# Output projection with tokens on partitions, a norm without its forward transposes, and the gated feed-forward merged into the blocks' loop

**Trace summary.** The page is one execution under the profiler, slowest core; times in us unless marked ns, Lnnn a source line. Parts: engine busy times, 40 slices in busy tenths (PEclk is TensorE's granted clock), DMA queues, the critical chain, the costliest instruction groups (busy, mean ns, idle before and its releaser), DMA issues. The chain is left out here.

```text
span 1284.0 us, 19315 instructions
## 1 busy us (share of the span) xinstructions
PE 1189.2 (93%) x5225; PEld 721.5 (56%) x5225; DVE 992.8 (77%) x3345; ACT 829.9 (65%) x1342; POOL 693.0 (54%) x848
## 2 busy tenths in 40 slices
PE   6999979958999999999999999999999997669967
PEld 5888854423545545545555455554554554548867
DVE  6999955546888888888888888888888877866446
ACT  2444432247788887887878878888788775535335
POOL 4887840224555545455555454554545576657775
PEclk9999989969999999999999999999999999679669
DMA  2000000040000200200200200200200020326553
GB/s 92 2 1 2 2 26 1 0 156 1 1 1 3 89 1 1 91 0 1 91 1 1 91 1 1 91 1 1 96 1 1 1 72 12 59 72 200 165 179 94
DMA packets 41881, 54.52 MB, mean 42 GB/s; under 512 B 13573, under 2 KB 31463, under 8 KB 41776
## 3 DMA queue, kind: packets, MB, share of 16 engines
q1 hardware_dynamic: 34608, 41.49, 10.3%
q0 software_dynamic: 7168, 11.81, 3.2%
HBM read 39.37 MB, written 24.66 MB: 50 GB/s over the span
## 5 line engine op out<-in xcount | busy, mean ns | idle before, releaser
L754 PE MATMUL bank<-xt,wf 128*128 128x512 f32 x512 | 241.0, 593 | 1.5 <-ACT c_second L957 1.5
L957 ACT ACTIVATE c_second<-bank,wf 128x512 f32<-128x512 f32 x256 | 175.5, 687 | 96.0 <-PE bank L754 82.6
L829 PE MATMUL bank<-c_second,wf 128*128 128x512 f32 x512 | 230.2, 592 | 0.0
L453 DVE TENSOR_SCALAR c_third<-bank,c_ln_mv,c_ln_rstd 128x128 f32<-128x128 f32 x512 | 174.6, 403 | 18.4 <-POOL c_ln_rstd L446 15.3
L433 DVE BATCH_NORM_STATS2 c_ln_st<-bank 128x6 f32<-128x128 f32 x512 | 113.9, 285 | 74.6 <-PE bank L426 74.6
L829 PEld LDWEIGHTS bank<-c_second,wf 128*128 128x128 f32 x512 | 97.0, 190 | 120.5 <-issue 120.5
L754 PEld LDWEIGHTS bank<-xt,wf 128*128 128x128 f32 x512 | 92.1, 190 | 94.0 <-issue 93.2
L446 POOL TENSOR_TENSOR c_ln_rstd<-c_ln_var,mhalf 128x4 f32<-128x4 f32 x128 | 132.3, 1033 | 10.0
L1379 POOL TENSOR_TENSOR c_first<-c_first 128x512 f32<-128x512 f32 x64 | 81.0, 1265 | 101.6 <-ACT c_first L989 101.6
L1396 POOL TENSOR_TENSOR c_third<-c_third,xt 128x512 f32<-128x512 f32 x64 | 81.9, 1280 | 75.5 <-ACT c_third L1011 75.5
L1404 POOL TENSOR_TENSOR c_third<-c_third,xt 128x512 f32<-128x512 f32 x64 | 81.5, 1273 | 64.5 <-ACT c_third L1032 64.5
(11 more groups left out here) (223 smaller groups left out, 2523.9 us busy)
## 6 DMA issues: line engine op xcount, KB each, us to landing
contrib<-zeros SPq DMA_DIRECT2D x32, 512.0 KB, 5.0
c_first<-in_wgu SPq DMA_DIRECT2D x32, 192.0 KB
c_first<-in_wd SPq DMA_DIRECT2D x32, 96.0 KB
wf<-in_w SPq DMA_DIRECT2D x8, 258.0 KB, 2.9
wf<-in_w SPq DMA_DIRECT2D x8, 256.5 KB, 3.0
xt<-in_xt SPq DMA_DIRECT2D x8, 256.0 KB, 5.1
rows<-base SPq DMA_DIRECT2D x8, 256.0 KB, 4.9
out<-c_third SPq DMA_DIRECT2D x32, 64.0 KB, 1.8
```

Of the source, the lines that this page charges most:

```text
L453: ts = dve.tensor_scalar(L.xn[:, c % L.ring, j, :], L.fwd[:, j * D:(j + 1) * D], L.mv[:, j, 0:1], L.rstd[:, c % 2, j:j + 1], ALU.subtract, ...
L754: pe.matmul(b_h[j % 2][:], k.wf1[:, g % 2, j * P:(j + 1) * P], k.xt[:, at(c)], start=True, stop=True).then_inc(hp_done, 1)
L829: mm = pe.matmul(b_g[:], k.wf2[:, g % 2, j * D:(j + 1) * D], h[:, c % 2, j, :], start=j == 0, stop=j == NF - 1)
L957: act.activation(h[:, c % 2, j, :], b_h[j % 2][:], ACT.Gelu_apprx_tanh, bias=k.wf1[:, g % 2, FF + j:FF + j + 1]).then_inc(hg_done, 1)
```

**Old kernel.**

- time, median of 3 (range): 1286.6 us (1285.41 to 1287.77)
- the profiled execution: time, span: 1287.02 us, 1284.0 us
- busy over the span: PE, DVE, ACT, POOL: 93%, 77%, 65%, 54%
- 200 us inside the blocks (400 to 600): PE, DVE, ACT, POOL: 199.52, 168.36, 162.29, 101.33 us; granted TensorE clock 1.00
- 25 us at the seam (250 to 275): PE, DVE, ACT, POOL: 14.37, 12.26, 8.36, 7.93 us; clock 0.80
- 15 us after it (275 to 290): PE, DVE, ACT, POOL: 9.23, 8.46, 8.57, 4.53 us; clock 0.66

**Reference program.**

```python
x = _layernorm(x + _L0_ffn_ref(x, ...))        # gated feed-forward, hidden 384
x = _layernorm(x + _L1_attn_ref(x, ...))       # the eight blocks
x = _layernorm(x + _L1_ffn_ref(x, ...))        # 64 experts, top 8

# _L0_ffn_ref
gate = x @ wg.T; up = x @ wu.T; return (silu(gate) * up) @ wd.T

# _L1_attn_ref, for each of 8 blocks
residual = x
Q = fmap(x @ Wq[i] + bq[i]); K = fmap(x @ Wk[i] + bk[i])    # fmap: elu + 1
value = x @ Wv[i] + bv[i]
KV = sum over the sequence of K * value; Ksum = the same of K
V = Q * KV / (Q * Ksum + eps)
x = _ln(gelu(V @ Wo[i] + bo[i]) + residual, ln1_s[i], ln1_b[i])
residual = x
h = gelu(x @ W1[i] + b1[i])                                 # 128 -> 512
x = _ln(gelu(h @ W2[i] + b2[i]) + residual, ln2_s[i], ln2_b[i])
```

**Patch.**

- The output projection of a chunk is computed as four products of 128 tokens each, with tokens on the output's partitions. Its bias lies along the free axis now, so VectorE adds it on the way out of PSUM, and ScalarE's Gelu works on SBUF in place.
- The first norm takes its input where GpSimd wrote it, in SBUF; its forward transposes are gone. The transposes back stay.
- The residual for this comes with tokens on partitions too: the normalised values of the second norm are kept in `k.base`, and GpSimd multiplies them by the norm's scale and adds its bias, two passes of 128 x 512 for each item (blocks 1 to 7; for the first block the feed-forward's norm writes them).
- The second norm's transposes back and its eviction move to the next repetition, behind q, k and v (`A_RET`).
- `stage_b` is gone: the same loop begins four repetitions earlier and does the feed-forward's 8 chunks in repetitions -4 to 3, with tails up to 6. Gate and up share one PSUM bank each (before two each), and in repetitions 0 to 3 ScalarE loads a third activation table.
- Several semaphores are joined.

```diff
 def norm_stats(dve, k, L, n, c):
-    dve.wait_ge(L.fwd_done, n + 1)
+    dve.wait_ge(L.y_ready if L.token_major else L.fwd_done, n + 1)
     for j in range(TPC):
-        st = dve.bn_stats(L.st[:, j, :], L.fwd[:, j * D:(j + 1) * D])
+        st = dve.bn_stats(L.st[:, j, :], L.tile(c, j))
...
-def stage_b(nc, k, a):
...
+        kept = k.base[:].rearrange("p (c j) d -> p c j d", j=TPC)
+        column = lambda g, i: k.by_column[:, g % 2, i * D:(i + 1) * D].unsqueeze(1).to_broadcast([P, TPC, D])
+        L1 = Norm(nc, ctx, sem, "c_ln1", None, b_back, k.eps6, quad(part(third, 2, 2)), 2, pair(part(third, 0, 2)), token_major=True)
+        L2 = Norm(nc, ctx, sem, "c_ln2", b_fwd, b_back, k.eps6, kept, NC, pair(part(third, 4, 2)))
...
+        A_WO, A_N1, A_W1, A_W2, A_N2, A_RET = 1, 2, 3, 4, 5, 6
+        HEAD = 4
+        chunk = lambda s, lag: s + HEAD - lag if 0 <= s + HEAD - lag < NC else None
...
+            def gate_up(c, j):
+                m = NJ * c + j
+                if m >= 1:
+                    pe.wait_ge(fsilu_done, m)
+                pe.matmul(b_h[0][:], fw[:, j * P:(j + 1) * P], k.xt[:, at(c)], start=True, stop=True).then_inc(proj_done, 1)
+                if m >= 1:
+                    pe.wait_ge(fh_done, m)
+                pe.matmul(b_h[1][:], fw[:, HIDDEN + j * P:HIDDEN + (j + 1) * P], k.xt[:, at(c)], start=True, stop=True).then_inc(proj_done, 1)
...
+            def out_product(s):
...
+                    for j in range(TPC):
+                        mm = pe.matmul(b_g[:, j * D:(j + 1) * D], qz[:, c % 2, j * TILE:(j + 1) * TILE], wo_kv[:, c % 2, :], start=True, stop=True)
+                    mm.then_inc(wo_done, 1)
...
-            for s in range(FROM + ROUTE):
+            pe.wait_ge(fw_done, 1)
+            for s in range(-HEAD, FROM + ROUTE):
                 r = s - FROM
-                if i := item(s, A_N1):
-                    n, g, c = i
-                    done(pe, L2.xn_done, s, A_N2 + 1)
-                    norm_fwd(pe, k, L1, n, c)
...
+                if i := item(s, A_RET):
+                    n, g, c = i
+                    done(pe, x1_done, s, A_N1 + 1)
+                    if not item(s, A_N1 + 1):
+                        pe.wait_ge(x_ready, n)
+                    norm_back(pe, k, L2, n, c)
+                if (c := chunk(s, 3)) is not None:
...
+                    norm_back(pe, k, B, c, c)
+                if (c := chunk(s, 2)) is not None:
+                    done(pe, L2.xn_done, s, A_N2 + 1)
+                    norm_fwd(pe, k, B, c, c)
+                if (c := chunk(s, 0)) is not None:
+                    gate_up(c, 0)
...
+                if (c := chunk(s, 0)) is not None:
+                    gate_up(c, 1)
+                    out_product(s)
+                    gate_up(c, 2)
...
-                    pe.matmul(b_g[:], wo_kv[:, c % 2, :], qz[:, c % 2, :], start=True, stop=True).then_inc(wo_done, 1)
+                if chunk(s, 0) is None:
+                    out_product(s)
...
-                if i := item(s, A_N2):
-                    n, g, c = i
-                    done(pe, x1_done, s, A_N1)
-                    if not item(s, A_N1):
-                        pe.wait_ge(x_ready, NC + n)
-                    norm_back(pe, k, L2, n, c)
...
+            def out_gelu(s):
+                if i := item(s, A_WO):
+                    n, g, c = i
+                    act.wait_ge(zb_done, n + 1)
+                    act.activation(g1[:], g1[:], ACT.Gelu_apprx_tanh).then_inc(g1_done, 1)
...
+                    if c == 0 or s >= 0:
+                        act.preload_act_table_set(SILU_SET)
...
+            def out_bias(s):
+                if i := item(s, A_WO):
+                    n, g, c = i
+                    dve.wait_ge(wo_done, n + 1)
+                    done(dve, L1.y_ready, s, A_WO + 1)
+                    dve.tensor_tensor(chunks(g1), chunks(b_g[:]), column(g, 0), ALU.add).then_inc(zb_done, 1)
...
+                if (i := item(s, A_RET + 1)) and i[1] < BLOCKS - 1:
+                    n, g, c = i
+                    pool.wait_ge(res_done, 2 * n + 1)
+                    pool.tensor_tensor(kept[:, c, :, :], kept[:, c, :, :], column(g, 2), ALU.add).then_inc(res_done, 1)
...
-                    pool.tensor_tensor(L1.y[:, c % 2, :], g1[:], k.xt[:, at(c)], ALU.add).then_inc(L1.y_ready, 1)
...
+                    pool.tensor_tensor(chunks(L1.y[:, c % 2, :]), chunks(g1), kept[:, c, :, :], ALU.add).then_inc(L1.y_ready, 1)
+                if (i := item(s, A_RET)) and i[1] < BLOCKS - 1:
+                    n, g, c = i
+                    if c == 0:
+                        weights(pool, g)
+                    pool.wait_ge(L2.back_done, n + 1)
+                    pool.tensor_tensor(kept[:, c, :, :], kept[:, c, :, :], column(g, 1), ALU.mult).then_inc(res_done, 1)
```

More of the change, by code:

```diff
@@ L35 @@
 W1COLS = 3 * D + 3
-O_LN1 = D + 1
+O_LN1 = D
 O_F1 = O_LN1 + 2
@@ L401, with __init__, tile @@
 class Norm:
-    def __init__(self, nc, ctx, sem, name, fwd_bank, back_bank, eps, xn=None, ring=2, y=None):
+    def __init__(self, nc, ctx, sem, name, bank, back_bank, eps, xn, ring, y, token_major=False):
         sb = lambda n, s: ctx.enter_context(nc.sbuf_tensor(f"{name}_{n}", s, F32))
-        self.fwd, self.back, self.eps, self.ring = fwd_bank, back_bank, eps, ring
-        self.mark, self.y = sb("mark", [P, 1]), sb("y", [P, 2, CH]) if y is None else y
+        self.bank, self.back, self.eps, self.ring, self.token_major = bank, back_bank, eps, ring, token_major
+        self.mark, self.y, self.xn = sb("mark", [P, 1]), y, xn
         self.st, self.mv = sb("st", [P, TPC, 6]), sb("mv", [P, TPC, 2])
         self.var, self.rstd = sb("var", [P, TPC]), sb("rstd", [P, 2, TPC])
[L410 to L413, removed]
+        self.y_ready, self.mv_done, self.rstd_done, self.xn_done, self.back_done = (
+            sem(f"{name[2:]}_{n}") for n in ("y_ready", "mv_done", "rstd_done", "xn_done", "back_done"))
+        self.fwd_done = None if token_major else sem(f"{name[2:]}_fwd_done")
+    def tile(self, c, j):
+        cols = slice(j * D, (j + 1) * D)
+        return self.y[:, c % 2, cols] if self.token_major else self.bank[:, cols]
 def wait_older(eng, sem, n, ago):
@@ L650, in stage_cd @@
         v, fl, lo = sb("v", [P, 2, TPC, E]), sb("fl", [P, 2, TPC, E], BF16), sb("lo", [P, TPC, E], BF16)
-        hot_hi, hot_lo = sb("hot_hi", [P, 3, TPC, E * 8], BF16), sb("hot_lo", [P, 2, TPC, E * 8], BF16)
-        pay = sb("pay", [P, 2, TPC, NG * P], BF16)
+        fourth, fifth, sixth = sb("fourth", [P, 6 * CH]), sb("fifth", [P, 4 * CH]), sb("sixth", [P, 4 * CH])
+        hot_hi = fourth[:].bitcast(BF16).rearrange("p (r j w) -> p r j w", r=3, j=TPC)
+        hot_lo = fifth[:].bitcast(BF16).rearrange("p (r j w) -> p r j w", r=2, j=TPC)
+        pay = sixth[:].bitcast(BF16).rearrange("p (r j w) -> p r j w", r=2, j=TPC)
         low = sb("low", [P, NT])
@@ L655, in stage_cd @@
         mask = side[:].bitcast(BF16)[:, :, :, 2 * E:3 * E]
+        fw = side[:].rearrange("p c j w -> p (c j w)")[:, 0:3 * HIDDEN]
+        fh = fourth[:].rearrange("p (r j w) -> p r j w", r=2, j=NJ)
+        fs = pair(part(sixth, 0, 2))
+        B = Norm(nc, ctx, sem, "c_ffn", b_fwd, b_back, k.eps5, kept, NC, pair(part(fifth, 0, 2)))
+        (fw_done, proj_done, fsilu_done, fh_done, down_done, ffn_ready, copied) = map(
+            sem, "fw_done proj_done fsilu_done fh_done down_done ffn_ready copied".split())
         got_mask = got.bitcast(BF16)[:, :, 2 * (D + E):2 * (D + E) + E]
@@ L751, in w1_half @@
                     for j in (first, first + 1):
+                        if n == 0 and j == 0:
+                            pe.wait_ge(fh_done, NC * NJ)
                         if n >= 1 or j >= 2:
@@ L781, in _ @@
                         weights(pe, g)
-                    pe.wait_ge(x_ready, n + 1)
+                    if n < NC:
+                        pe.wait_ge(ffn_ready, n + 1)
+                    else:
+                        pe.wait_ge(x_ready, n + 1 - NC)
                     done(pe, qf_done, s, 1)
@@ L788, in _ @@
                     pe.matmul(b_v[:], w[:, 2 * D:3 * D], k.xt[:, at(c)], start=True, stop=True).then_inc(v_done, 1)
+                if i := item(s, A_RET):
[5 more added lines that the diff above has]
+                if (c := chunk(s, 3)) is not None:
+                    if c >= 1:
+                        pe.wait_ge(ffn_ready, c)
+                    done(pe, x1_done, s, A_N1 + 1)
+                    done(pe, x_ready, s, A_RET)
+                    norm_back(pe, k, B, c, c)
[4 more added lines that the diff above has]
+                    gate_up(c, 0)
+                if (c := chunk(s, 1)) is not None:
+                    if c >= 1:
+                        pe.wait_ge(B.y_ready, c)
+                    done(pe, zb_done, s, A_WO + 1)
+                    done(pe, g2_done, s, A_W2 + 1)
+                    for j in range(NJ):
+                        pe.wait_ge(fh_done, NJ * c + j + 1)
```

(134 more changed lines are left out.)

186 lines of the change are left out of this document (87 added, 99 removed).

**Estimate beforehand.** TensorE was taken to set the pace, at 12.26 us a repetition. Gains of 19 us in full repetitions and 21 at the seam, less 4 in the drain, made 36 us: 1250 us predicted, between 1229 and 1273.

**Outcome.** New time over old: 0.9916, so faster.

| | before | after |
|---|---|---|
| time, median (range) | 1286.76 us (1285.41 to 1287.77) | 1275.68 us (1274.69 to 1277.21) |
| ratio, 95% interval | | 0.9916 (0.9898 to 0.9933) |
| span of the profiled execution | 1284.0 us | 1273.7 us |

The change made the kernel 11 us faster; 36 us were forecast, and the time lies above the range (1229 to 1273 us). First the busy line of the page after: TensorE has 25 us less, VectorE 69 us more, GpSimd 141 us more than before.

What follows compares the result with a forecast made beforehand.

Steps and rivals of the forecast that it cites:

- 19 us in the full repetitions: Some 60 full repetitions: 0.3 us gained in each, as new GpSimd passes would cost VectorE part of the lower bound's 26 us.
- 4 us lost in the drain at the end: End of the kernel: the later return of the second norm lengthens the drain by some 4 us.
- the seam's term of 21 us: Feed-forward's first product to fifth q product: 119 us becomes 98, four feed-forward steps about 35, four mixed steps about 15 each.
- What TensorE saves: Each repetition: four forward transposes of the first norm go, 0.44 us; the output projection in four narrow products counts even.
- The lower bound of 11.82: A full repetition's TensorE work after the change, 12.26 us before; 26 us over some 60 repetitions, not all expected.
- The price of a pass: VectorE beside GpSimd: a minimum takes 1.45 us instead of 0.43, so each new pass may cost up to 1 us.
- the 11.5 to 12.5 that were forecast: VectorE's time in each repetition, from 10.3 us, with a bias addition of about 0.7 us and two new GpSimd passes.
- a little for the tails: At the seam: an unspecified small allowance on top of the feed-forward and mixed steps, within the 98 us.

Runs made afterwards that it cites:

- the run with four passes in a row: Changed kernel with GpSimd's multiplication by the norm's scale moved directly behind its bias addition, both while VectorE normalises: 1397.3 us, ratio to before 1.086.

**Why the prediction was wrong.**

The forecast was 1250 us, 36 us less, from 19 us in the full repetitions, 21 at the seam between the feed-forward and the blocks, and 4 us lost in the drain at the end. The change gave 11 us: by the starts of the q products 9.6, 0.2 and 0.5, in the same order (repetition 0 is the first with a q product; lead is how far the changed kernel is ahead at one).

The main cause is that the seam's gain did not last. The lead was 25.5 us at the fifth repetition's q product and 0.2 us six repetitions later: 15.5 us went where the feed-forward's last chunks run beside the blocks, and 9.8 us where one-time constants fall on VectorE. The step that failed is the seam's term of 21 us: it holds some 3 us for the tails (98 less 35 and four times 15), and nothing for the constants. The gain of a full repetition was mis-sized besides, by half.

1. **What TensorE saves: right.** Four forward transposes less were counted as 0.44 us in each repetition, and the output projection in four narrow products as even. The output projection took 0.89 us after and 0.86 before, and where nothing held TensorE (every other repetition when GpSimd's new addition was moved elsewhere) a repetition took 11.65 us against 12.27 before. The lower bound of 11.82 was even too high: the second norm's transposes back, 0.62 us to the next TensorE instruction before, take 0.44 in their new place.

2. **The full repetitions: mechanism right, size wrong.** The forecast said that VectorE might pay up to 1 us for each new GpSimd pass (one instruction over 128x512) beside it, and took 0.3 us of gain for each of some 60 repetitions; it was 0.18, 9.6 us over 53 repetitions instead of 19. The first norm's normalisation now reads SBUF and writes SBUF. Undisturbed it takes 1.11 to 1.12 us for four instructions, less than the 1.37 us from PSUM, but the change puts GpSimd's new addition exactly where it begins, and another pass right behind: it takes 3.02 us. TensorE waits for it in each repetition, and this wait is 0.40 of the 0.44 us above the 11.65. Shown from both sides: with that one pass moved the kernel took 1261.3 us, and with both new passes put beside the normalisation 1397.3 us, with the same instructions for VectorE. Moving the addition gave only part of the 0.44 us (11.88 us on the mean), since in its new place it delays the second norm's root, and every other repetition is 12.12 us long.

   The price of a pass was right: one instruction that it delays, 1.45 us for 0.43. The normalisation took 1.12 us beside no pass, 2.08 beside one, 3.02 beside two, 3.98 beside three and 5.03 beside four, 0.94 to 1.05 us for each. Only the addition is an extra hold; the pass behind it held the next minimum before (1.45 us), which now takes 0.41. VectorE's busy time in a repetition went from 10.34 to 11.53 us (190.8 of 200 us), the low end of the 11.5 to 12.5 that were forecast, though these ends don't follow from the terms named for them (10.3, 0.7 and two passes at up to 1 us reach 13.0). What the 0.3 us left out is the place: it should have asked which of VectorE's instructions had *become* of the kind that is held, which passes stand beside them, and whether TensorE waits for the one that is held.

   The Trainium skill has this rule: "GPSIMD Engine Reference", section Key points, says that GpSimd shares its SBUF interfaces with VectorE, in contention with VectorE instructions in a two-port mode or with two SBUF inputs, and "VectorE: DVE Perf Modes", section Why PSUM operands drop a tier, says that an operand in PSUM rules the two-port mode out. The trace agrees: the normalisation from PSUM kept 1.37 us beside a pass, the one from SBUF was held to 3.02, 3.98 and 5.03 us beside two, three and four passes. In which mode it ran no run shows.

3. **The seam: gained, then lost.** The stretch from the feed-forward's first product to the fifth repetition's q product was forecast at 98 us after 119; it took 94 (185.61 to 279.48), 25 us less. But the forecast stopped counting there, with "a little for the tails".
   - 15.5 us went in repetitions 4 to 7, where the feed-forward's last chunks run beside the first blocks. Part of that is the feed-forward's work that moved there, part is waiting: VectorE takes the feed-forward's norm ahead of the blocks' and waits 1.4 us for GpSimd's root in each, while TensorE stands (4.19 us in repetition 4, 3.82 in repetition 5) and goes on at 1.2 GHz (granted clock 0.50 from 291.2 to 294.2 and from 311.6 to 314.8 us). The moved work is about 4.8 us, an estimate from the distances between starts (a down product of 2.57 us, five groups of transposes at 0.44). With VectorE's order in repetition 4 put right (the feed-forward's addition and the blocks' first norm ahead of the feed-forward's norm) that repetition fell from 20.35 to 15.63 us, repetition 5 rose by 1.0, and the kernel took 1271.9 us. That is 3.8 of the 15.5 us; the wait of 3.82 us in repetition 5 stayed, and what repetitions 5 to 7 lose has no experiment of its own.
   - 9.8 us went in repetitions 8 and 9. There VectorE makes one-time constants and GpSimd eight copies from them. Before, this fell on a VectorE that had slack (12.85 and 12.31 us for the repetitions, 12.27 usual); now they took 18.97 and 16.02 us. With the same work moved ahead of repetition 0, where the feed-forward runs alone, the two took 12.60 and 12.08 us and the kernel 1266.9 us, although 3.4 us came back by repetition 5.

4. **The drain: wrong by its 4 us.** At the last q product the changed kernel was 9.8 us ahead, at the end 10.3: the later return of the second norm cost nothing on balance.

5. **What is accounted for, and what is luck.** With GpSimd's addition moved, the constants ahead of repetition 0 and repetition 4 put right, all in one kernel, it took 1252.1 us: the three edits bring back 23.6 of the 25.7 us that were missing. That this is so near the forecast 1250 is in part luck. The full repetitions then give 19.2 us, as forecast, but 13.8 us of the seam's lead last where 21 were counted, and the drain gives 0.9 where 4 were to be lost.

**What to carry to other kernels.**

A gain at a seam between two stages is not counted until the later stage runs at its usual pace: list one recurring instruction of both kernels by repetition, and see what is left of the lead. When an operand moves from PSUM to SBUF, ask which GpSimd passes run beside the VectorE instruction that now works SBUF to SBUF, and who waits for that instruction; a pass beside the statistics or beside the normalisation from PSUM held neither here. A pass that is moved away delays what GpSimd has to do behind it: here a root, by which half of the repetitions stayed long. One-time work that hid in an engine's slack comes back when a change fills that engine.

**What the runs showed of the hardware.**

Beside GpSimd passes, VectorE's SBUF-to-SBUF `tensor_scalar` gets through at about one instruction for each pass. By the single records of the run with four passes in a row (their starts 1.23 to 1.29 us apart), the normalisation's four instructions, 1.12 us together when undisturbed, took 1.29 to 1.37 us each, and each ended 0.08 us after its pass (5.03 us in all). In the changed kernel itself the first and the fourth took 1.29 and 1.30 us beside the two passes, and the second and third began in the pause of 0.47 us between them and took 0.33 us each (3.02 us in all). So a row of short instructions there costs as much as the passes beside it, however short they are.

Statistics that read SBUF were not held: 0.87 us for four beside a pass (609.41 us), as from PSUM (0.88 us).
